# Two alternating accumulators in the collecting pass of a graph network

**Trace summary.** How to read it: one execution, slowest core, us unless ns; L and a number is a source line. 1 busy time by engine, 2 the same in 40 slices (tenths; PEclk the granted TensorE clock), 3 DMA queues, 4 the chain that set the end, 5 groups by cost and what they waited for, 6 DMA issues and landing times. The chain is left out here.

```text
span 6645.3 us, 146099 instructions
## 1 busy us (share of the span) xinstructions
PE 5010.9 (75%) x38446; PEld 3430.0 (52%) x38447; DVE 3773.6 (57%) x7746; ACT 2892.0 (44%) x7664; POOL 2817.1 (42%) x2743
## 2 busy tenths in 40 slices
PE   6679999995059999997555566666776997996675
PEld 3468888884025555554555544444443554554232
DVE  9788888886866666665677666666663002002001
ACT  7689999995014444443000266666662001001000
POOL 0047777777117777776000277777771000000000
PEclk9789999997569999998777788888887998997988
DMA  1010000001013333333444355555554664665886
GB/s 43 2 3 3 3 3 3 3 3 24 11 32 105 108 106 107 106 105 96 121 111 108 94 139 143 139 138 138 138 142 147 198 202 152 196 191 201 316 320 217
DMA packets 580919, 734.20 MB, mean 110 GB/s; under 512 B 117132, under 2 KB 495958, under 8 KB 580470
## 3 DMA queue, kind: packets, MB, share of 16 engines
q1 hardware_dynamic: 494098, 611.49, 28.8%
q0 software_dynamic: 86720, 121.68, 8.0%
HBM read 469.18 MB, written 263.67 MB: 110 GB/s over the span
## 5 line engine op out<-in xcount | busy, mean ns | idle before, releaser
L1326 POOL DMA_INDIRECT ag_got<-table,ag_slot x880 | 925.0, 1051 | 316.9 <-issue 278.2
L605 POOL DMA_INDIRECT edges_by_src<-place_row,place_place x880 | 898.6, 1021 | 325.4 <-issue 302.5
L972 POOL DMA_INDIRECT messages_by_dst<-send_msg,send_slot x880 | 872.9, 992 | 324.2 <-issue 270.0
L996 PE MATMUL send_got<-arena,send_hot 128*128 x5280 | 711.5, 236 | 103.3 <-DVE send_hot L1083 54.3
L996 PEld LDWEIGHTS send_got<-arena,send_hot 128*128 128x128 bf16 x5280 | 511.0, 97 | 351.1 <-issue 180.5
L1299 ACT ACTIVATE ag_piece<-ag_sums 128x392 f16<-128x392 f32 x1100 | 491.2, 507 | 279.9 <-PE ag_sums L1357 278.3
L1343 PE MATMUL ag_part<-ag_sel,ag_got 128*128 128x128 f32 x1760 | 357.4, 354 | 326.8 <-DMA ag_got<-table,ag_slot 323.0
L943 ACT ACTIVATE send_piece<-send_sums 128x392 f16<-128x392 f32 x660 | 291.8, 496 | 652.2 <-PE send_sums L1013 643.0
L1343 PEld LDWEIGHTS ag_part<-ag_sel,ag_got 128*128 128x128 f32 x1760 | 333.8, 261 | 380.2 <-issue 352.9
L474 PE MATMUL look<-place_base,acc 128*128 128x49 f32 x3520 | 495.1, 281 | 9.7 <-ACT place_same L400 9.5
L672 POOL COPY layer_tiles<-acc 128x896 f32 x21 | 19.7, 936 | 1130.2 <-PEq L748 567.3
(11 more groups left out here) (406 smaller groups left out, 10176.2 us busy)
## 6 DMA issues: line engine op xcount, KB each, us to landing
adjacency<-ag_piece SPq DMA_DIRECT2D x1100, 98.0 KB
ag2a_panel<-adjacency SPq DMA_DIRECT2D x106, 784.0 KB, 4.3
ag2b_panel<-adjacency SPq DMA_DIRECT2D x106, 784.0 KB, 4.3
ag3a_panel<-adjacency SPq DMA_DIRECT2D x106, 784.0 KB, 5.9
ag3b_panel<-adjacency SPq DMA_DIRECT2D x106, 784.0 KB, 5.9
adjacency<-send_piece SPq DMA_DIRECT2D x661, 98.0 KB, 1.7
col_got<-messages_by_dst SPq DMA_DIRECT2D x110, 528.0 KB, 3.9
edges_by_src<-place_row,place_place POOLq DMA_INDIRECT x880, 2.1
```

The lines of the kernel that those rows point to most:

```text
L605: nc.gpsimd.indirect_dma_start(k["edges"], bass.IndirectOffsetOnAxis(ap=place[:, g, u:u + 1], axis=0), row[:, g, u, :], None).then_inc(sca ...
L972: nc.gpsimd.indirect_dma_start(k["msgs"], bass.IndirectOffsetOnAxis(ap=slot[:, g, u:u + 1], axis=0), msg[:, g, u, :], None).then_inc(scatt ...
L996: last = nc.tensor.matmul(got[q][:, u, :], hot[:, q, n, u, :], arena[:, m, bass.ds(at[u] + n, 1), :].rearrange("p t d -> p (t d)"), start= ...
L1326: nc.gpsimd.indirect_dma_start(got[:, g, u, :], None, table, bass.IndirectOffsetOnAxis(ap=slot[:, g, u:u + 1], axis=0)).then_inc(arrived[g ...
```

**Timings so far.**

| what | value |
|---|---|
| median of 3 runs | 6648.56 us (6643.06 to 6649.67) |
| profiled execution, own time | 6647.09 us |
| profiled execution, span | 6645.3 us |
| VectorE busy over the span | 3773.6 us (57%) |
| TensorE matmul busy over the span | 5010.9 us (75%) |
| collecting stage, first to last product of `col_part` | 3160.4 to 3700.0 us |
| granted TensorE clock in it, 3160 to 3300, 3300 to 3500, 3500 to 3704 us | 0.77, 0.76, 0.74 |
| first load of messages issued, first `dloc` of the stage | 3154.6 us, 3158.8 us |
| one load of a turn (528 KB), issue to landing, median | 3.9 us |

**Task.**

```python
h = jnp.maximum(_layernorm(x, axis=-1), 0.0)
...
msg = alpha[:, :, None] * xh[row]                       # one message per edge, 4 heads x 32
out = jax.ops.segment_sum(msg, col, num_segments=n)     # added up by destination
...
x = x + out                                             # then the next layer
```

**Modification.** A second accumulator of the same size is laid over `arena`, a buffer that holds nothing of use in this stage. Chunks with an even place in their turn are added into `acc`, those with an odd place into the second. Each add waits for the last add but one instead of the last. Both accumulators are cleared at the start, and one instruction adds the second into `acc` at the end. The one-hots are made as before.

```diff
+    second = k["arena"][:].rearrange("p m t d -> p (m t d)").bitcast(fp32)[:, 0:NP + P]
+    sums = (acc[:], second)
...
                 for u in range(U):
 
-                    dve.wait_ge(added, i * (BODY * U) + (r * U + 2 * U + u))
-                    w = acc[:, bass.ds(at[u], P)]
+                    dve.wait_ge(added, i * (BODY * U) + (r * U + 2 * U + u - 1))
+                    w = sums[u % 2][:, bass.ds(at[u], P)]
                     v.tensor_tensor(w, w, part[:, r % 2, u, :], ALU.add).then_inc(added, 1)
 
-            v.memset(acc[:], 0.0).then_inc(added, 2 * U)
+            for n in range(2):
+                v.memset(sums[n], 0.0).then_inc(added, U)
...
                 add(last, r)
+            dve.wait_ge(added, TURNS * U + 2 * U)
+            v.tensor_tensor(acc[:], acc[:], second, ALU.add).then_inc(joined, 1)
+            dve.wait_ge(joined, 1)
```

More of the change, by code:

```diff
@@ L1141, in collect_messages @@
         first = s.enter_context(nc.psum_tensor("col_first", [P, 2, 512], fp32))
-        fetched, spread, landed, located, selected, summed, added, kept, *arrived = s.enter_context(semaphores(
-            nc, "fetched", "spread", "landed", "located", "selected", "summed", "added", "kept",
+        fetched, spread, landed, located, selected, summed, added, joined, kept, *arrived = s.enter_context(semaphores(
+            nc, "fetched", "spread", "landed", "located", "selected", "summed", "added", "joined", "kept",
             *[f"arrived{r}" for r in range(SLOT_RING)]))
```

**After the run.** The edit saved 2.2% of the run time.

The changed kernel takes 6505.33 us (median; 6498.02 to 6511.99) where the kernel before takes 6649.11 us beside it: 0.9784 of its time, with a 95% interval of 0.977 to 0.9799, so about 144 us less. The profiled executions differ by 149.1 us in span (6645.3 to 6496.2 us).

What follows compares the result with a forecast made beforehand. VectorE was taken to set the pace of the collecting stage: 123 us saved over 110 turns, less about 13 us for join and second memset, net 110 us, giving 6538 us, range 6495 to 6590.

Steps and rivals of the forecast that it cites:

- VectorE bounds the stage: Collecting stage: VectorE sets the pace, with a turn of 4.47 us, of which eight adds take 3.22 us.
- The new pitch is 0.21 to 0.25 us: Adds of the collecting stage: pitch falls from about 0.41 us to 0.21 to 0.25 us, eight taking 1.7 to 2.0 us.
- the lower bound that was named: Turn of the collecting stage: 3.0 to 3.3 us expected, with the 1.25 us outside the adds unchanged.
- TensorE as the second limit: Collecting stage: sixteen matmul records hide at 2.02 us, but at 3.75 us would hold a turn at about 3.85 us.
- a mean turn of 3.35 us: Collecting stage, higher clock in most turns: 1.12 us less per turn, 123 us over 110 turns.
- Join and second memset: Added work, 6400 columns each: up to 7.7 us each, memset partly hidden behind first loads, together about 13 us.
- The way to end slower: Gap between adds is issue of the register-addressed instruction; pitch stays, join and memset remain: 6662 us; chance of slower 0.04.

**Why the prediction was right, and which of its terms was off.**

A turn is one batch of eight one-hots and eight adds on VectorE, with sixteen matmul records on TensorE. The main cause of the measured outcome: each add had waited for the semaphore of the add right before it, so that 0.42 us passed between starts of adds that are busy for 0.29 us, on the engine that sets the pace of the stage. With a wait for the last add but one they start every 0.21 us and overlap. Putting the old wait back alone, with both accumulators, memsets and join left in, put the kernel at 1.0015 of the time before (interval 1.0005 to 1.0024), where the whole change is at 0.9784 (0.977 to 0.9799). With two accumulators in place the wait is thus worth about 153 us, and the rest of the change costs about 10 us.

- **VectorE bounds the stage.** Right. A turn was 4.47 us whether TensorE's sixteen records took 2.02 or 3.75 us, and VectorE waited for TensorE only 3.3 us over the whole stage.
- **The new pitch is 0.21 to 0.25 us, by a row of seven independent instructions elsewhere at 0.21 us each.** Right, at the lower end: 0.21 us. Eight adds fell from 3.22 us to about 1.75 us, and the steady turn from 4.47 to 3.00 us, the lower bound that was named. The row was read slightly high, as its 1.45 us were divided by seven: each of the seven is busy for 278 ns, so their starts are (1.45 - 0.28) / 6 = 0.20 us apart. Read in the same way the adds before started 0.42 us apart, not 0.41. Half of 0.42 us is the 0.21 us that came; with three accumulators the pitch went only to 0.20 us, that of the row. So two limits lie 0.01 us apart here, and the chain of every second add is still the upper one. The Trainium skill, VectorE: DVE Perf Modes, section "The DRAIN you can't avoid", reports eight copies that took the same time with a semaphore after each as with one after the last. The adds here do not agree that waiting is free: every add signals its semaphore in both kernels, and the pitch is 0.42 us or 0.21 us by which add is waited for. For this case the measurement decides.
- **TensorE as the second limit, and a mean turn of 3.35 us.** This is the mis-sized term. The forecast put the mean turn above even the 3.0 to 3.3 us that it gave VectorE alone, for turns held at about 3.85 us by TensorE's lower clock, without a count of them; 1.12 us were left of the saving per turn. It expected the higher clock in most turns, and more turns ran at it than its sum allowed: the granted clock of the stage rose from 0.75 to 0.91, while TensorE's idle time before its products fell from 231.4 to 143.9 us. Steady turns after the change ran at the higher clock with 2.02 us for the sixteen; 3.75 us came back after the end of the loop's body, where TensorE had stood idle for about 4 us. Five turns were held by it, at 4.30 us each, about 6.5 us together, and VectorE waited for TensorE 9.6 us in all. The forecast's mean lay 0.35 us above the steady turn that came, 38 us over 110 turns, by the upper half of its pitch and by low-clock turns that mostly did not come. The saving is 1.47 us in a steady turn, and 1.40 us in the mean from 4.92 to 3.52 us: 153 us over 109 intervals instead of 123 us. Both means lie above the steady turns, by 0.45 and 0.52 us, mostly for the stop in the next point.
- **The stop at the end of the loop's body.** The sum started from the steady 4.47 us and left this stop out on both sides. VectorE stands there without a releaser in the trace, 36.3 us over the stage before, 26.4 us after. A second stop, behind the first add of the next turn, grew from 3.6 to 12.5 us, so that the two together are 39.9 us before and 38.9 us after: leaving them out on both sides cost the forecast almost nothing. With the old wait and two accumulators they were 27.7 and 5.7 us. What causes the stops, or moves them, no run here settles.
- **Join and second memset, about 13 us.** Near: 6.8 us for the join and 4.6 us of delay by the memset, 11.4 us. From the one-hot instructions' 1.23 us for 1024 columns each was estimated at up to 7.7 us; the memset itself took 5.39 us.
- **The way to end slower: the gap is issue of the register-addressed adds, which would keep the pitch.** Ruled out: the same register-addressed adds start every 0.20 to 0.21 us once their wait is looser.

**What to carry to other kernels.**

Look for a run of short instructions on the engine that sets the pace, each of which waits for the one before it: the wait costs the semaphore's time and also the overlap with the neighbour, here half of the pitch. Two destinations in turn, with the wait moved one instruction back, brought the adds here within 0.01 us of the pitch that three reached, and the third's clearing and joining used up what it won. A target for the new pitch is read from a row of independent instructions of the same size on the same engine, from start to start, and a second engine's clock is to be judged for the tighter schedule, not copied from the looser one.

**What the runs showed of the hardware.**

- Two independent 128x128 fp32 adds on VectorE, each 0.28 to 0.29 us by the profile, start 0.20 us apart. The profile's duration of an instruction is thus no bound on its rate: 287 ns busy each, 0.20 to 0.21 us of pitch.
- An add that waits for the semaphore of the add before it starts 0.42 us behind that one: 0.29 us of the add and 0.13 us until the next. It does so also where the two write different buffers.
- With the shorter turns of VectorE, TensorE's granted clock in the stage rose from 0.75 to 0.91 (and to 0.94 with three accumulators, by the window below), without any change of TensorE's work, and with the old wait put back it was 0.74; its 1760 records went from 311.4 us busy to 249.3 and 241.3 us. (The line gives the window, its us, busy us and count of each engine, granted clock, DMA share, GB/s.)

```profile
3167.00:3540.00 373.00, 241.26 (x1760) 222.87 (x1760) 320.81 (x1097) 22.67 (x105) 0.00 (x0) 0.94 0.59 153
```
